# Images 1 to 3 of a scan, attention and expert kernel: sums by accumulating DMAs, and side work moved between engines

### What is the reference?

```python
# B=4 images, D=384 channels, 32x32 (L=1024), K=4 directions, N=16 states
def step(h, inp):                       # selective scan, 1024 steps
    dtt, ut, bt, ct = inp
    h = h * jnp.exp(dtt[..., None] * A) + (dtt * ut)[..., None] * bt[:, :, None, :]
    return (h, jnp.einsum('bkdn,bkn->bkd', h, ct))
...
ys = _selective_scan(u, dt, A, Bs, Cs)
ys = ys + Ds.reshape(K, D)[None, :, :, None] * u
y = _cross_merge(ys, H, W)              # sum of the four directions
# layer norm over channels, weight and bias, gelu
...
x = x + _L0_conv_ref(_gn(x), ...)
t = _to_tokens(x)
t = t + _L1_attn_ref(_ln_t(t), Wq, Wk, Wv)       # one causal head of 384, here over the 1024 tokens
# top 2 of 4 experts, HID = 1536
h = jax.nn.gelu(jnp.einsum('bsd,edh->ebsh', x, w1) + b1[:, None, None, :], approximate=False)
y = jnp.einsum('ebsh,ehd->ebsd', h, w2) + b2[:, None, None, :]
t = t + jnp.einsum('bse,ebsd->bsd', masked, y)
```

### What does the change do?

- In images 1 to 3 the sums of tiles 1 and 2 are transfers issued by GpSimd that add `h` into `acc`; GpSimd still adds tile 0, and all tiles at the turn of the layout. VectorE waits for the transfer before it scans the tile again.
- `halves` is at most 1 (before, 2 from slot 20 on): VectorE multiplies one half tile by C, GpSimd the rest.
- TensorE's norm sums are issued a half at a time in separate parts of the slots.
- The causal mask is added by a TensorE matmul of the identity with `tri`; the softmax scaling is a diagonal matrix in the matmul that turns the probabilities, where VectorE scaled them.
- The second biases are added to each expert's output before its gate is multiplied in; the separate matmuls and adds are gone.
- `acc` is started by ScalarE where it was VectorE.
- In image 0 the rows of the next direction go through another PSUM bank.

```diff
+        SUM_DMA = (1, 2)
-        PACE = (0, 5, 5, 5, 10, 10, 12, ...
+        PACE = (0, 0, 5, 5, 10, 10, 12, ...
         def halves(b, k, n):
             ...
-            return 2 if k * N + n >= SIDE else 1
+            return 1
+        def by_dma(b, k, n, j):
+            return b >= 1 and j in SUM_DMA and (k, n) != (0, 0) and not (k == TURN and n < 2)
+        def count_sums():
+            ...   # for every sum: the semaphore it raises, and its count then
+        def previous(b, k, n):
+            ...   # the slot before
             # GpSimd
-            def total(b, k, n, j, count):
+            def total(b, k, n, j):
                 ...
                 pool.wait_ge(hc_done, (kk * N + n) * CT + (j + 1))
+                if by_dma(b, k, n, j):
+                    done, count = sums[previous(b, k, n) + (j,)]
+                    pool.wait_ge(done, count)
+                    pool.dma_start(acc[:, j, :], h[:, j, :], accum_op=ALU.add).then_inc(acc_dma[j], 16)
+                    return
...
                         product(b, k, n, 0)
                         product(b, k, n, 1)
-                        total(b, k, n, 0, 1)
-                        total(b, k, n, 1, 1)
+                        if by_dma(b, k, n, 1):
+                            total(b, k, n, 1)
+                            total(b, k, n, 0)
+                        else:
+                            total(b, k, n, 0)
+                            total(b, k, n, 1)
                         product(b, k, n, 2)
-                        total(b, k, n, 2, 1)
+                        total(b, k, n, 2)
             # ScalarE
+            def start_sum(b, j):
+                act.wait_ge(u_ready, b * CT + (j + 1))
+                act.wait_ge(acc_turned, (b - 1) * CT + (j + 1))
+                act.activation(acc[:, j, :], u[:, j, :], ACT.Copy, scale=dsum[:, j:j + 1]).then_inc(acc_init, 1)
             # VectorE, scan
-                else:
-                    dve.wait_ge(acc_done, t + 1)
+                elif (b, k, n) != (0, 0, 0):
+                    done, count = sums[previous(b, k, n) + (CT - 1 if is_int(b, 1) and k == 0 and n == 0 else j,)]
+                    dve.wait_ge(done, count)
             # VectorE, maximum and weights
-                dve.tensor_tensor(sc[:, i * P:w], sc[:, i * P:w], tri[:], ALU.add).then_inc(sm_step, 1)
-                dve.tensor_scalar(prob[r][:, 0:w], prob[r][:, 0:w], rinv[:, r:r + 1], None, ALU.mult).then_inc(p_norm, 1)
+                dve.tensor_scalar(diag[:, r, :], ident[:], rinv[:, r:r + 1], None, ALU.mult).then_inc(p_norm, 1)
-            def second_biases(b):
-                for i in range(CT * NH):
-                    dve.wait_ge(b2_full, b * (CT * NH) + (i + 1))
-                    t = x1[:, i // NH, (i % NH) * HALF:(i % NH + 1) * HALF]
-                    dve.tensor_tensor(t, t, banks(PY + i % CT), ALU.add).then_inc(b2_add, 1)
             # VectorE, expert_out
-                dve.tensor_tensor(y, y, tiles(gbc[:]), ALU.mult).then_inc(y_scale, 1)
+                for o in range(CT):
+                    ins = dve.scalar_tensor_tensor(out=y[:, o, :], in0=y[:, o, :], scalar=b2_sb[:, o, ec // NH:ec // NH + 1],
+                                                   in1=gbc[:], op0=ALU.add, op1=ALU.mult)
+                ins.then_inc(y_scale, 1)
             # TensorE
-            def norm_mean(bank, src):
-                for s in range(NH):
-                    over_channels(bank, src, s).then_inc(ln_mean, 1)
+            def norm_mean(bank, src, s):
+                over_channels(bank, src, s).then_inc(ln_mean, 1)
+                pe.matmul(banks(PY, 2)[:, i * P:w], ident[:], tri[:], start=False, stop=True).then_inc(s_full, 1)
-                    mm = pe.transpose(banks(PH, 2)[:, s * P:(s + 1) * P], prob[i % 2][:, s * P:(s + 1) * P], ident[:])
+                    mm = pe.matmul(banks(PH, 2)[:, s * P:(s + 1) * P], prob[i % 2][:, s * P:(s + 1) * P], diag[:, i % 2, :],
+                                   start=True, stop=True)
```

More of the change, by code:

```diff
@@ L154, in build @@
         acc_done = sem("acc_done")
+        acc_dma = [sem(f"acc_by_dma_{j}") for j in range(CT)]
         acc_pe = sem("acc_tensor")
@@ L303, in build @@
         LATER_USES = len(first_uses) - K * USES
+        def by_dma(b, k, n, j):
+            return b >= 1 and j in SUM_DMA and (k, n) != (0, 0) and not (k == TURN and n < 2)
+        def count_sums():
+            counts, by_pool, by_queue = {}, 0, [0] * CT
+            for b in range(NB):
+                for k in range(K):
+                    for n in range(N):
+                        for j in range(CT):
+                            if b == 0 and j < SUM_PE:
+                                continue
+                            if by_dma(b, k, n, j):
+                                by_queue[j] += 16
+                                counts[b, k, n, j] = acc_dma[j], by_queue[j]
+                            else:
+                                by_pool += 1
+                                counts[b, k, n, j] = acc_done, by_pool
+            return counts
+        def previous(b, k, n):
+            if n:
+                return b, k, n - 1
+            return (b, k - 1, N - 1) if k else (b - 1, K - 1, N - 1)
+        sums = count_sums()
         def pieces(m, part):
@@ L359, in experts @@
             def experts(b):
+                sp.wait_ge(q_full, b * TT + TT)
                 for e in range(NE):
@@ L416, in image_loads @@
                 if k == GN_K and n == SUM_N - 2:
-                    sp.wait_ge(acc_done, (b * K + k) * (N * CT) + 3 * CT)
+                    sp.wait_ge(acc_done, sums[b, k, 1, CT - 1][1])
                     group_blocks()
@@ L542, in _, with scan_squares, norm_squares @@
             act.wait_ge(b1_full, 16)
-            act.wait_ge(c_mem, 6)
+            act.wait_ge(c_mem, 5)
             act.activation(nega, ch[:, :, ALOG:ALOG + K * N], ACT.Exp).then_inc(c_exp, 1)
-            def norm_squares(c, src, sq, both=False):
+            def scan_squares(b):
+                act.wait_ge(acc_turned, b * CT + CT)
                 for s in range(NH):
-                    act.wait_ge(ln_cent, c * NH + (NH if both else s + 1))
-                    act.activation(half(sq, s), half(src, s), ACT.Square).then_inc(ln_sq, 1)
+                    act.activation(half(tmp, s), half(x1, s), ACT.Square).then_inc(ln_sq, 1)
+            def norm_squares(b, i, sq):
+                for s in range(NH):
+                    act.wait_ge(ln_cent, (b * 2 + i) * NH + (s + 1))
+                    act.activation(half(sq, s), half(xln, s), ACT.Square).then_inc(ln_sq, 1)
+            def start_sum(b, j):
+                act.wait_ge(u_ready, b * CT + (j + 1))
+                act.wait_ge(acc_turned, (b - 1) * CT + (j + 1))
+                act.activation(acc[:, j, :], u[:, j, :], ACT.Copy, scale=dsum[:, j:j + 1]).then_inc(acc_init, 1)
             def norm_rstd(c):
@@ L575, in copy_rows @@
                     act.wait_ge(c_store, kk * 16)
[L576 to L578 removed]
+                if from_first(b, k):
+                    act.wait_ge(first_full, first_use(b, k, s) + 1)
+                else:
+                    act.wait_ge(row_full, rows_use(b, k, s) + 1)
+                rows = banks(PO if from_first(b, k) else RB)
+                act.activation(xd[:, part], rows, ACT.Copy)
+                act.activation(bcs[:, k % 2, part], rows, ACT.Copy).then_inc(split_step, 1)
             def split_middle(b, k):
[L582 removed]
+                if from_first(b, k):
+                    act.wait_ge(first_free, first_use(b, k, NH - 1) + 1)
+                else:
+                    act.wait_ge(row_free, rows_use(b, k, NH - 1) + 2)
                 act.activation(bcs[MID:, k % 2, :], rest[MID:, :], ACT.Copy).then_inc(split_step, 1)
@@ L629, in first_window @@
                     return
+                if is_int(b, 0):
+                    if rows_at(b, k, n) is not None:
+                        copy_rows(*after, rows_at(b, k, n))
+                    if n - DT_N in range(CT):
+                        step_sizes(*after, n - DT_N, 0, PO)
+                        step_sizes(*after, n - DT_N, 1, RB)
+                    return
                 if n == DT_N:
@@ L633, in first_window @@
                     split_last(*after)
-                if n - DT_N in range(CT) and is_int(b, 0):
-                    step_sizes(*after, n - DT_N, 0, PO)
             def second_window(b, k, n):
                 after = following(b, k)
-                if rows_at(b, k, n) is not None:
+                if rows_at(b, k, n) is not None and not is_int(b, 0):
                     copy_rows(*after, rows_at(b, k, n))
@@ L649, in second_window @@
                     return
-                if n - DT_N in range(CT) and is_int(b, 0):
-                    step_sizes(*after, n - DT_N, 1, PO)
+                if is_int(b, 0):
+                    if n == DT_N:
+                        split_middle(*after)
+                    if n == DT_N + 1:
```

(91 more changed lines are left out.)

125 lines of the change are left out of this document (67 added, 58 removed).

### What does the profiler show before the change?

The page is one execution under the profiler, slowest core; times in us unless marked ns, Lnnn a source line. Parts: engine busy times, 40 slices in busy tenths (PEclk is TensorE's granted clock), DMA queues, the critical chain, the costliest instruction groups (busy, mean ns, idle before and its releaser), DMA issues.

```text
span 4461.8 us, 26460 instructions
## 1 busy us (share of the span) xinstructions
PE 3525.3 (79%) x8961; PEld 1635.8 (37%) x9068; DVE 3294.7 (74%) x2096; ACT 2019.8 (45%) x2086; POOL 3082.3 (69%) x1423
## 2 busy tenths in 40 slices
PE   5656555557799998476898989376999997889999
PEld 2222222225334333244443433154343433644444
DVE  6898888889788888989788888898788886210000
ACT  2434244344465656453565656344566554211111
POOL 3787677789788988788789988798799885000000
PEclk8777777778799999778899999687999998989999
DMA  2111111101122233201232332111232231012222
GB/s 81 48 47 43 43 42 53 48 34 59 64 95 94 95 101 104 65 34 59 72 102 93 103 101 95 53 34 55 90 109 95 101 102 65 22 36 78 71 77 71
DMA packets 79295, 316.23 MB, mean 71 GB/s; under 512 B 9116, under 2 KB 16172, under 8 KB 79160
## 3 DMA queue, kind: packets, MB, share of 16 engines
q1 hardware_dynamic: 79160, 314.53, 20.9%
HBM read 306.57 MB, written 7.93 MB: 70 GB/s over the span
## 4 chain that ended last, share of the span: by engine, by line
PE 35%; DVE 28%; POOL 14%; ACT 12%; issue 10%; another core or an unknown queue 0%; DMA 0%; POOLq 0%; SPq 0%; DVEq 0%; ACTq 0%
DVE h L927 16%; PE ps L1428 12%; PE ps L1446 10%; POOL acc L513 7%; POOL h L497 7%; DVE dbu L912 5%; ACT ps L603 4%; PE ps L1176 3%; PE ps L1295 3%; ACT L603 2%; ACT hid L722 2%; DVE dtu L903 1%; ACT L722 1%; PE ps L1218 1%; PE ps L1355 1%
## 5 line engine op out<-in xcount | busy, mean ns | idle before, releaser
L497 POOL TENSOR_TENSOR h<-h,cbc 128x1024 f32<-128x1024 f32 (+1 forms) x768 | 1577.6, 2057 | 542.0 <-DVE h L927 538.3
L927 DVE TENSOR_TENSOR_SCAN h<-ps,dbu 128x1024 f32<-128x1024 f32 x768 | 1755.9, 2286 | 168.4 <-ACT ps L603 140.4
L513 POOL TENSOR_TENSOR acc<-acc,h 128x1024 f32<-128x1024 f32 x620 | 1471.6, 2386 | 123.7 <-DVE h L938 63.1
L603 ACT ACTIVATE ps<-dt,ch 128x1024 f32<-128x1024 f32 x768 | 858.9, 1118 | 1505.7 <-DVE h L927 1503.7
L1446 PE MATMUL ps<-hid,ring 128*128 128x512 f32 x2304 | 1077.3, 610 | 7.6 <-ACT gvar L565 5.4
L1428 PE MATMUL ps<-xln,ring 128*128 128x512 f32 x2304 | 1055.9, 604 | 34.3 <-ACT dt L593 23.7
L912 DVE TENSOR_TENSOR dbu<-dtu,ps 128x1536 f32<-128x1536 f32 (+2 forms) x576 | 898.8, 1560 | 206.6 <-PE ps L1261 174.6
L1428 PEld LDWEIGHTS ps<-xln,ring 128*128 128x128 f32 x2304 | 445.4, 194 | 566.6 <-issue 526.1
L1446 PEld LDWEIGHTS ps<-hid,ring 128*128 128x128 f32 x2304 | 445.7, 195 | 537.2 <-issue 506.0
L722 ACT ACTIVATE hid<-ps,b_sb 128x512 f32<-128x512 f32 x384 | 256.8, 686 | 455.4 <-PE ps L1428 453.7
L1261 PE MATMUL ps<-bcs,sel 128*128 128x512 bf16 (+2 forms) x496 | 191.9, 387 | 328.3 <-DVE dbu L912 225.9
(11 more groups left out here) (129 smaller groups left out, 2240.0 us busy)
## 6 DMA issues: line engine op xcount, KB each, us to landing
ring<-in_wpk SPq DMA_DIRECT2D x192, 768.0 KB, 4.2
cbc<-c_rows SPq DMA_DIRECT2D x256, 512.0 KB, 3.7
spare<-in_x SPq DMA_DIRECT2D x7, 1536.0 KB, 7.9
out<-x SPq DMA_DIRECT2D x4, 1536.0 KB, 6.2
ring<-qk_rows SPq DMA_DIRECT2D x4, 576.0 KB, 6.0
ring<-in_wqkv SPq DMA_DIRECT2D x4, 576.0 KB, 7.0
tmp<-in_gmat SPq DMA_DIRECT2D x4, 448.0 KB, 3.5
u<-in_x SPq DMA_DIRECT2D x1, 1536.0 KB, 7.9
```

The source lines that it names most:

```text
L497: pool.tensor_tensor(h[:, j, first:], h[:, j, first:], cbc[:, n % 2, first:], ALU.mult).then_inc(hc_done, 1)
L513: pool.tensor_tensor(acc[:, j, :], so_far[:, j, :], h[:, j, :], ALU.add).then_inc(acc_done, count)
L603: act.activation(banks(DA, 2), dt[:, k % 2, j, :], ACT.Exp, scale=nega[:, j, n + k * N:n + k * N + 1]).then_inc(da_done, 1)
L927: dve.tensor_tensor_scan(rev(h[:, j, :], k), rev(banks(DA, 2), k), rev(dbu[:, n % 2, j, :], k), 0.0, ALU.mult, ALU.add).then_inc(scan_done, 1)
```

### What were the times without the change?

| what | value |
|---|---|
| time, median of 3 runs | 4465.66 us (4465.62 to 4466.05) |
| profiled execution: own time / span | 4463.97 us / 4461.8 us |
| PE busy | 3525.3 us (79%) |
| DVE busy | 3294.7 us (74%) |
| POOL busy | 3082.3 us (69%) |
| ACT busy | 2019.8 us (45%) |
| DMA, mean | 71 GB/s |
| chain that ended last | PE 35%, DVE 28%, POOL 14%, ACT 12%, issue 10% |

### What was predicted before the run?

No engine was taken to rule alone; the chain passes from scan to decay to matmul. Some 28 of 35 us saved per image gave 84 us for three, the tail about 10: 4466 to about 4370 us, range 4300 to 4460.

### Did it help?

New time over old: 1.0082, so slower.

The changed kernel takes 4503.43 us (median of 4 runs, 4497.52 to 4506.54) where the kernel before takes 4465.85 us: a ratio of 1.0082, 95% interval 1.0065 to 1.0100. It is 0.8% slower, clear of the scatter, and outside the range that was given.

A forecast was written before the change was run, and what follows sets the result against it.

The forecast's parts named there:

- the check that a landing fits into a slot: Scans of images 1 to 3: landing at twice 3.7 us, plus scan and product, makes 12.1 us, inside a 14 us slot.
- The rival that was named: Tile 2's loop: transfers landing after about 11 us make it 15.7 us, about 4620 us in all; slower had chance 0.17.
- Image 0 is hardly touched: Image 0's scan: the change was taken to alter its time hardly at all; no saving was counted.
- It pays by what it allows: VectorE's product with C, images 1 to 3: one half tile for two, saving about 16 us per image.
- four fifths of a saving: Images 1 to 3: of 35 us saved per image on VectorE, some 28 should reach the end.
- The milder rival named beside it: Images 1 to 3: issue time on GpSimd eats the gain only; no chance of its own given.
- The side work: VectorE, per image: softmax scaling about 8 us less, start of sums 4.2 us, second-bias adds 3.9 us, mask adds gone.
- 84 us with the narrower product: Images 1 to 3: total gain expected at the end, some 28 us for each image.
- The tail's 10 us: Last image's side work, with nothing beside it: loses its bias and norm handovers, about 10 us.
- about 8 us less: VectorE's softmax scaling, per image: 11.9 us becomes eight 128-column operations, saving about 8 us.
- Two-input operations over SBUF a little faster with less GpSimd work: VectorE, images 1 to 3: such operations speed up beside less GpSimd work, worth a few us per image.

### Why was the prediction wrong?

The prediction was 4370 us, 96 us less than before; the kernel took 4503.43 us, 38 us more.

**The main cause: a scan of tile 1 or 2 writes over the `h` that its accumulating transfer reads, so it waits until that transfer has landed.** VectorE's scans waited 201.7 us in all for landings, and the kernel was 123.7 us longer for it. With the sums back on GpSimd, and VectorE's wide product with them, and the rest of the change kept, the kernel took 4379.77 us; with the transfers kept in number, size and place but adding a constant tile, so that no scan waited for a landing, 4379.76 us. The changed kernel's 4503.43 us less either is 123.7 us. (The adding of a constant leaves the scan's own products out of the sum; the four runs of that kernel scatter from 4369.66 to 4387.48 us.) The issue time on GpSimd (880 ns each, 366 times) and the traffic (a transfer share of 0.67 in its expert stretch, 0.63 in the changed kernel's) were in the second of these kernels in full, and together with the narrower product they cost nothing net.

**The step that failed** was the check that a landing fits into a slot (one state of one direction), so that the wait was put at nothing: "even at twice that, 7.4 us, with 2.3 us of scan and 2.4 us of product it makes 12.1 us, inside the 14 us of a slot". The typical landing was in its reach: the median was 6.4 us. But a typical landing was set against an average slot, and the loop was summed as if its parts followed each other at once. Landings ran from 4.5 to 12.6 us; GpSimd's queue put the add of tile 0 between the end of a scan and the product of tile 2 (1.9 us in one loop of tile 2, between its scans at 1608.16 and 1624.68 us); an issue came 0.3 us after its product. That loop took 16.5 us with a landing of 9.34 us. 74 scans waited, 2.7 us each on average. The rival that was named, landings of about 11 us in every slot and 4620 us, had the mechanism and overstated its size: only 74 scans waited, for 366 transfers. Half-width transfers, with a median landing of 5.1 us, brought back 59 us; cutting the weight loads beside them to a twelfth of their bytes brought back 30 us, with the median at 5.5 us. So sharing the transfer engines with the weights is a part of it. What the longest landings, still 11.7 us then, are made of was not settled.

The Trainium skill, in "DMA: Bandwidth & Descriptors", section "Anatomy of one DMA", fits a transfer issued by GpSimd as 2.0 us plus bytes over 436e3, which for these 512 KB makes 3.2 us, an estimate from that page. The trace does not agree for an accumulating transfer beside other traffic: 4.5 us at the least, 6.4 us in the median, and the measurement decides. That a good part does not go with the bytes does agree: halving them took 1.3 us off the median.

**"Image 0 is hardly touched" was wrong.** It became 42 us shorter, and that part of the change put alone into the kernel before gave 4424.63 us, 41 us less. In the kernel before, TensorE's step-size matmuls of image 0 waited 55.3 us for ScalarE to empty a bank that two halves shared; with step sizes in two banks, rows in one of their own and the order to go with it, that wait was gone. Which of these three gave the 41 us was not tried apart. The diff showed the part, and the wait stood in the trace of the kernel before.

**"It pays by what it allows", the narrower product, did not come out.** VectorE did save what was reckoned, 49.4 to 31.5 us in the stretch of one image. But without the waits for landings the kernel was no faster than with wide products and all sums on GpSimd, though VectorE was busy 90 us less and GpSimd 427 us less. The time went into other waits: over the whole kernel scans waited 186.8 us for ScalarE's decays and 67.9 us for GpSimd's add of tile 0, where with all sums on GpSimd it was 156.7 and 12.6 us. That is 85 us more, near the 90 us that VectorE was spared. The prediction counted four fifths of a saving on an engine that is 86% full (789.77 of 920 us); what was measured for it, with the sums off GpSimd that made it possible, is nothing. The narrower product alone was not run. The milder rival named beside it, that the issue time on GpSimd eats the gain, fits this part and is not shown by itself.

**The side work** was right in direction and too large. Images 1 to 3 took 2850.9 us with all sums on GpSimd, and 2885.7 us in the kernel before with only image 0's part: 35 us for the moved side work. Predicted for these images were 84 us with the narrower product, which was 16 of the 35 us reckoned per image; without it that leaves about 46 us. Norm sums, mask, biases and the start of the sums were not tried one by one. The tail's 10 us were 6 us. One term had the wrong sign: the softmax scaling, "about 8 us less" per image, went from 11.9 to 17.9 us. Its eight operations of 128 columns took 2,238 ns each beside GpSimd's work and 286 ns in the tail, where GpSimd stands still. Width is the smaller part of such a price: in the tail of the kernel before, 1024 columns took 752 ns. The Trainium skill, in "SBUF — State Buffer", section "Who interferes with whom", says that a `tensor_scalar` in a two-port mode and GpSimd shut each other out for whole instructions; the trace agrees with such a block, as 2.2 us is near the length of one GpSimd operation (2.3 to 2.7 us) and far from that of 128 columns. It does not explain all: with all sums on GpSimd, more work there, they took 1,277 ns on average over images 1 to 3, against 2,305 ns in the changed kernel. Why was not tried.

**The predicted time and the kernels without the wait.** With all sums on GpSimd the kernel came within 10 us of the 4370 us predicted, but that is not the prediction come true: 41 us of its 86 us are image 0, which was put at nothing, 35 us the side work beside the scans and 6 us the tail, and the narrower product is not in it.

**Two-input operations over SBUF a little faster with less GpSimd work: right for one of them.** The multiplication of step size and input fell from 2,200 to 1,871 ns, 33 operations over images 1 to 3 (900 to 3700 us), 11 us together. The addition of the scan's result to `x` did not: 2,122 ns before, 2,254 ns after, over 1830 to 2750 us. What the 11 us were worth in time was not tried.

### What carries over to other kernels?

Before a sum or store inside a recurrence becomes a transfer, write down the whole loop from one use of the buffer to the next, with the queue of the engine that issues and the longest landing rather than the median, and set it against the shortest slot, not the average. If the loop does not hold, give the transfer a source that the recurrence does not write next: the same transfers, with the narrower product beside them, cost nothing net once no scan waited for them. How to do that with a correct sum, as by a second buffer for `h`, was not tried. And look for the stretch of a diff that its title leaves out; here the use of PSUM banks in image 0 was worth more (41 us) than the moved side work of three images (35 us).

### What did the runs show of the hardware?

- An accumulating transfer of 512 KB from SBUF to SBUF landed after 4.5 us at the least, 6.4 us in the median and 12.6 us at the most; one of 256 KB after 3.3, 5.1 and 9.8 us.
- Its issue took 880 ns in GpSimd's record, but the next GpSimd operation began 0.61 us after it, and the issue itself came 0.30 us after the product that it waited for. In the loop from 1606.71 to 1615.25 us the records of the add and the product behind it are 0.3 us longer (2.67 and 2.63 us for 2.35), yet the product began 2.33 us after the add, as adds and products do without transfers. From the end of the product at 1609.07 us to the end of the next one at 1614.94 us are 5.9 us, of which an add and a product take 4.7: a transfer took about 1.2 us of GpSimd's time (an estimate from these rows), where an add takes 2.3 to 2.4 us.
- A VectorE `tensor_scalar` of 128 columns took 286 ns with GpSimd idle and 2,238 ns beside it when GpSimd also issued transfers; 1,277 ns beside a GpSimd that did all the sums and issued none.
- Filling the transfer engines, in the experts' stretch from a share of 0.28 to 0.63, moved the median landing of the C rows, over the whole kernel, only from 3.7 to 4.3 us.
